# Layer 3's attention: scores, maxima and shifts one slice later in the software pipeline, the first half's shift sent after all three parts

## What was changed

For layer 3 alone `lag` becomes 2 (as in layer 0), so `shift_slice` becomes (6, 2) instead of (5, 1). In a turn, the plain scores of `nxt` run in slices 2 to 7 instead of 1 to 7, the last two pairs of `cur` in slices 0 and 1 instead of the last one in slice 0; the shift of the second half is made in slice 2 instead of 1, that of the first half in slice 6 instead of 5. SyncE sends the first half's shift behind `low`, ahead of reading the stack, instead of between `high` and `middle`. The making of the parts and the place of the transposed scores stay where they were.

```diff
         turn_new = 2 if causal else 3
-        lag = 1 if causal else 2
+        lag = 1 if causal and not rope else 2
         shift_slice = (4 + lag, lag)
-        shifts_after = 1 if rope else 3
+        shifts_after = 3
         split = turn_new + (2 if rope else 1)
```

## The program it belongs to

```python
xn = _layernorm(x)
Q = rope(xn @ W_q.T); K = rope(xn @ W_k.T); V = xn @ W_v.T      # per head
scores = where(causal, Q @ K.T / sqrt(8), -inf)
head = softmax(scores) @ V
s = head @ W_o.T
g = silu(moe_ffn(xn))
x = x + s * g
```

## Where the time went without the edit

| | |
|---|---|
| time, median of 3 runs | 1918.66 us (1916.49 to 1919.09) |
| profiled execution | 1922.15 us, its span 1920.5 us |
| busy, whole span | PE 1554.9 us (81%), VectorE 1140.6 (59%), ScalarE 896.8 (47%), GpSimd 581.5 (30%) |
| mean granted clock of TensorE | 0.913 |
| four full turns of layer 3 (by the windows view) | 20.4 to 20.5 us each; PE 17.6 to 17.9 busy, VectorE 14.5 to 16.3, ScalarE 9.7 to 11.2 |

### Its profile

The page is one execution under the profiler, slowest core; times in us unless marked ns, Lnnn a source line. Parts: engine busy times, 40 slices in busy tenths (PEclk is TensorE's granted clock), DMA queues, the critical chain, the costliest instruction groups (busy, mean ns, idle before and its releaser), DMA issues. The chain is left out here.

```text
span 1920.5 us, 42703 instructions
## 1 busy us (share of the span) xinstructions
PE 1554.9 (81%) x12353; PEld 1077.3 (56%) x12368; DVE 1140.6 (59%) x3814; ACT 896.8 (47%) x2125; POOL 581.5 (30%) x829
## 2 busy tenths in 40 slices
PE   0798889876889949979993888888866958888887
PEld 0465666552333327768882665666544736666665
DVE  3677777754566534534442787777751246787784
ACT  0466666652455524435551664555432314555554
POOL 0011111111255346632221334444441023333331
PEclk9999999996899969989996898888877968999998
DMA  6333332318950001111115432333302333344442
GB/s 229 91 75 69 66 66 66 72 29 259 290 174 1 1 12 34 33 41 58 60 56 138 100 95 80 86 86 83 82 6 81 99 81 85 84 99 95 94 92 43
DMA packets 215011, 162.62 MB, mean 85 GB/s; under 512 B 22504, under 2 KB 197958, under 8 KB 214508
## 3 DMA queue, kind: packets, MB, share of 16 engines
q1 hardware_dynamic: 197504, 134.53, 27.4%
q0 software_dynamic: 10496, 19.31, 4.0%
q10 hardware_dynamic: 6892, 7.30, 1.1%
HBM read 69.70 MB, written 92.80 MB: 85 GB/s over the span
## 5 line engine op out<-in xcount | busy, mean ns | idle before, releaser
L472 ACT ACTIVATE prob<-T 128x384 f32<-128x384 f32 (+1 forms) x768 | 364.5, 525 | 124.0 <-PE T L291 91.6
L250 PE MATMUL S<-tri,ident_b 128*128 128x256 bf16 x512 | 152.1, 297 | 104.1 <-DMA stack<-parts_dram 59.4
L574 DVE TENSOR_REDUCE rowmax<-S 128x1 f32<-128x128 f32 x512 | 145.4, 284 | 132.5 <-PE S L269 130.0
L575 DVE TENSOR_REDUCE rowmax<-S 128x1 f32<-128x256 f32 x512 | 212.7, 415 | 0.0
L577 DVE TENSOR_REDUCE rowmax<-S 128x2 f32<-128x512 f32 x256 | 164.7, 686 | 51.6 <-PE S L273 51.6
L313 PE MATMUL O<-prob,vaug 128*32 128x256 f32 (+1 forms) x3072 | 187.3, 363 | 1.4 <-ACT prob L472 1.4
L696 POOL TENSOR_TENSOR X<-X,gated 128x256 f32<-128x256 f32 (+1 forms) x48 | 35.1, 731 | 414.0 <-DVE gated L637 412.8
L269 PE MATMUL S<-stack 65*128 65x256 bf16 x512 | 150.9, 295 | 0.0
L250 PE MATMUL T<-tri,ident_b 128*128 128x256 bf16 x512 | 148.6, 290 | 1.1 <-ACT prob L472 0.8
L289 PE MATMUL T<-stack 128*128 128x256 bf16 x512 | 147.8, 289 | 0.0
L460 ACT ACTIVATE oTn<-O 128x256 f32<-128x256 f32 x192 | 73.5, 383 | 151.3 <-PE O L313 151.2
(11 more groups left out here) (404 smaller groups left out, 3843.7 us busy)
## 6 DMA issues: line engine op xcount, KB each, us to landing
stack<-parts_dram SPq DMA_DIRECT2D x192, 192.0 KB, 3.6
parts_dram<-parts SPq DMA_DIRECT2D x96, 192.0 KB, 2.3
sparse_x<-zeros SPq DMA_DIRECT2D x1, 16896.0 KB, 61.8
sparse_y<-zeros SPq DMA_DIRECT2D x1, 16896.0 KB, 121.5
parts_dram<-parts SPq DMA_DIRECT2D x96, 128.0 KB, 1.9
parts_dram<-parts SPq DMA_DIRECT2D x96, 64.0 KB, 1.6
prob<-sparse_x SPq DMA_DIRECT2D x72, 64.0 KB, 1.8
sparse_y<-prob POOLq DMA_DIRECT2D x72, 64.0 KB, 1.8
```

The costliest lines, as they stand in the source:

```text
L250: pe.matmul(bank[:, 0:384].rearrange("p (a c) -> p a c", a=3)[:, 0:3:2, :], m.ident_b[:, :], m.tri2[:, tri, :, :], start=True, stop=False, ...
L472: act.activation(m.prob[:, h % PRING, 0:W], m.T[h % 2][:, 0:W], ACT.Exp, scale=scale)\
L574: dve.tensor_reduce(m.rowmax[:, 0, h:h + 1], S[:, 0:128], AX.X, ALU.max)
L575: r = dve.tensor_reduce(m.rowmax[:, 1, h:h + 1], S[:, 128:384], AX.X, ALU.max)
```

## On the chip

New time over old: 0.990, so faster.

The changed kernel took 1899.31 us (median of 5 runs, 1894.54 to 1908.45) against 1918.66 us (1915.46 to 1920.0): ratio 0.990, 95% interval 0.987 to 0.993.

The account below looks back on a forecast made before the run. TensorE's stall for the stack in layer 3 was taken as the cost: a 1.6 us wait in place of 2.1 saves 0.5 us over about 15 turns, 7 us, less 1 to 2 at the drain: 1913 us, range 1902 to 1924.

Parts of the forecast that it names:

- The old wait would nearly vanish: Layer 3, slice 1: TensorE's 2.10 us stall for the stack nearly vanishes once the first plain scores move to slice 2.
- The new wait for the shift: Layer 3, slice 0: the later first-half shift lands near 1727.6, TensorE is ready at 1726.0, so about 1.6 us of waiting.
- the landing: Time for the sent shift to arrive, taken as 1.6 us from the smallest part's transfer, an estimate.
- The rest of the turn: Layer 3's 20.53 us turn outside its 2.10 us stall: no arithmetic added or removed, no other gain counted.
- The clock: TensorE's granted clock in layer 3: the prediction had no term for it, counting only 0.5 us a turn over about 15 turns.
- The drain: End of layer 3: the short last turn holds the later shift, which costs 1 to 2 us.
- The way to the other side: Layer 3: second shift 0.5 us late, first 2.1 or more; turns grow some 0.5 us, about 1927 us; slower: chance 0.19.

## Afterwards

### Why the kernel became faster, and by more than predicted

**The main cause.** Layer 3's turn had one long wait of TensorE, 2.0 us for the stack in slice 1, and a wait of 0.6 us for the row maxima in slice 6. The change removes both and puts in one of about 1.4 us for the later shift, with some short gaps, told below: at full clock the mean turn goes from 20.39 us to 19.54 (means of two profiles each), 0.85 us in each of 14 turns, about 12 us. The remainder of the measured gain is the clock. Behind the wait of 2 us the granted clock fell to half in some of the turns; no fall followed one of 1.4 us alone. The 14 turns together took 297.9 and 294.1 us in two profiles before, 275.7 and 273.7 in two after, 21.3 less in the mean; take away 14 x 0.85 = 12, and some 9 us remain in the long turns, with the fewer falls. TensorE's own busy time in the 14 turns says the same: 260.0 and 254.2 us before, 249.1 and 247.6 after, 8.8 less in the mean, though a turn at full clock keeps it busy for 17.7 us in both kernels. That a long wait brings the falls is shown by putting one back: with TensorE waiting in slice 1 for both halves of the next sequence's stack (2.76 to 3.41 us), the changed kernel had a fall in each of 14 turns and took 1968.71 us against 1924.85 of the kernel before. For the waits of 2 us it is read from the eight profiles: after the first of the 14 turns, every fall followed a wait of TensorE of 1.77 us or more.

**Which line does what.** With the order of sending alone the kernel took 0.994 of the time before (0.991 to 0.996), by fewer long turns: its turn at full clock was 20.39 us, the same as before, since 1.33 us of waiting for the shift and 0.50 for the stack cost as much as 2.0 at one place. With the lag alone it took 1.002 (0.999 to 1.005): the later shift then held back the middle and low parts behind it in SyncE's queue, and the stack landed later by as much as its use. Both together took 0.990 and 0.988 in two series. The order splits the wait, and with that fewer falls came; the lag, only once the order is changed, takes 0.85 us off the turn.

**The old wait would nearly vanish: right.** The prediction held that moving the first plain scores behind slice 2's transposed scores would hide the stack's landing. In the changed kernel no wait for the stack is left in the steady turns; waiting for its first half at the old place again added 0.66 us to the turn. The stack was forecast to have over two microseconds to spare; it has about one, an estimate: put back in slice 1, the wait for the first half was 0.3 to 0.9 us, and the first use stands 1.54 us behind that place (1709.36 and 1710.90).

**The new wait for the shift: right in kind, a little too large.** It was put at 1.6 us and measured 1.35 to 1.38. The term that was off is the landing, taken as 1.6 us behind the end of the two issues, from a transfer of 64 KB. (The low part, put at 1725.83, is ready at 1725.23 + 0.68 = 1725.91 by its row, which changes the sum by less than 0.1.) The chain of waits of the changed kernel shows it:

```profile
1723.20 0.67 SPq L204
1723.91 1.78 DMA stack<-shift
1725.74 0.28 PE T L250
```

The second issue ends at 1723.20 + 1.35 = 1724.55, and TensorE starts at 1725.74, 1.19 us later: the landing, 1.78 us, is counted from the start of the second issue and so overlaps it. The 0.4 us that this saves are halved by TensorE, which was ready 0.19 us before the end of the issues, and not 0.02 behind it.
The Trainium skill, "DMA: Bandwidth & Descriptors", section "Anatomy of one DMA — SWDGE (gpsimd) path", puts the fixed cost of a transfer issued from GpSimd at about 2.0 us whatever its size; for transfers issued from SyncE this trace has 1.78 us for 4 KB beside 1.6 us for 64 KB, which agrees in kind (the small one isn't faster), with a smaller figure.

**The rest of the turn: wrong, taken as unchanged.** The prediction's turn without its stall was 20.53 - 2.10 = 18.43 us; after, it is 19.47 - 1.38 = 18.09. Slices 5 and 6 account for 0.31 of these 0.34 us: from the first transposed score of slice 5 to that of slice 7 they took 4.75 us before and take 4.44 now. There the wait of TensorE's scores in slice 6 for VectorE's maxima, 0.66 us, which the forecast left out, went away, and several shorter gaps of TensorE came up in its place. Before (TensorE and VectorE, in order of time):

```profile
1721.79 0.28 PE L250 MATMUL T<-tri,ident_b 128*128 128x256 bf16 x1
...
1722.32 0.17 DVE L589 TENSOR_TENSOR maxparts<-rowmax,maxparts 128x16 bf16<-128x16 f32 x1
...
1724.17 0.28 DVE L574 TENSOR_REDUCE rowmax<-S 128x1 f32<-128x128 f32 x1
...
1724.84 0.28 PE L250 MATMUL S<-tri,ident_b 128*128 128x256 bf16 x1 [0.66 <-DVE rowmax L575]
...
1726.54 0.28 PE L250 MATMUL T<-tri,ident_b 128*128 128x256 bf16 x1
```

and after:

```profile
1718.19 0.28 PE L250 MATMUL T<-tri,ident_b 128*128 128x256 bf16 x1
...
1719.94 0.28 DVE L574 TENSOR_REDUCE rowmax<-S 128x1 f32<-128x128 f32 x1
...
1721.42 0.17 DVE L589 TENSOR_TENSOR maxparts<-rowmax,maxparts 128x16 bf16<-128x16 f32 x1
...
1722.63 0.28 PE L250 MATMUL T<-tri,ident_b 128*128 128x256 bf16 x1
```

Before, the two short instructions on the half's maxima (0.41 us with their gaps) stood ahead of slice 5's maxima, for which TensorE waited; one slice later they stand behind them. That it is the lag which does this is shown: the wait totals 8 us in the kernels with the old lag and 0.4 us in those with the new one, whatever the order of sending. That it is these two instructions is read from the order of time and wasn't tried by itself.

**The clock: wrong, left out.** This is the step that failed most. The sum took the gain of one turn at full clock times 15 and put the clock at nothing, without a reason, while the page before already showed two of its 40 slices of the span, at the start of layer 3, at 0.6 and 0.8 of full clock (the 33rd and 34th digit):

```profile
PEclk9999999996899969989996898888877968999998
```

The 12 us of the turns at full clock alone would have given about 1907 us, inside the forecast range; the some 9 us of the long turns took the kernel below it. In a long turn of the kernel before, TensorE waited 2.15 us, the granted clock was then 0.50 (1.2 of 2.4 GHz) for about 7 us, and the turn took 23.5 us instead of 20.4. With waits of 2.76 to 3.41 us put in, the kernel took 1.026 of the time before.
The Trainium skill, "TensorE: Matmul & The Clock Gate", "Part 1: The HAM clock gate", says that the throttled level is the default, that activity releases it, and that this gate has two levels; the trace agrees on the levels, with windows of 1.00 before and 0.50 behind the wait, and 1.00 again some 7 us later.

**The drain: wrong, but small.** One to two microseconds were taken off for the last, short turn. Ramp and drain together are 68.8 and 68.5 us before, 68.7 and 68.9 after: nothing that can be told apart. The last turn does hold the later shift, a wait of 1.85 and 1.59 us in the two profiles, but the wait for the stack that stood there before, 3.52 and 2.06 us, went with it, and the forecast left that out.

**The way to the other side came about only in the last turns.** The second half's shift, feared late by 0.5 us in each turn, brings a wait in the last two of the 14 turns alone, 0.31 and 0.60 us in one profile, 0.39 and 0.43 in the other; these turns last 19.9 to 20.1 us. In the turns before them the only wait for a shift is that of slice 0.

Summed: 12 us at full clock instead of 7, some 9 by the long turns instead of 0, and nothing at the drain, 21 us by the profiles against 19.35 and 23.67 by the medians of two series.

### What to carry to other kernels

In a software pipeline over engines that run in program order, a transfer's user and its place in the issuing queue have to move together: here the later use gained nothing while the queue still sent a late small transfer ahead of the early large ones (1.002 of the time before). Count a stall of TensorE with what it does to the clock behind it, and forecast from the mean over all turns of the stage, not from a clean one: here two waits of 1.3 and 0.5 us were cheaper than one of 2.0 (0.994 of the time before), at the same length of a clean turn. When steps move by a slice, look at what they stood in front of on the other engines.

### What the runs showed of the hardware that was not expected

The granted clock fell behind idle stretches of TensorE of about 2 us, in some turns and not in others of the same execution: after 1.94 and 2.15 us in two turns, not after 2.21 us in another (and in a second profile not after 2.43 us), and in all twelve turns with one of 2.76 to 3.41 us beside another of about 1.4. In the changed kernel's first profile it fell once after the first turn, behind a wait of 1.80 us, but not behind one of 1.77. What decides between the turns with equal waits stays open. The same transfer of 4 KB for the shift took 1.78 us from issue to landing for the first half and 3.40 and 3.91 us for the second half in the last two full turns, where it came late; why stays open.
